# Local attention: the output product moves to the bank of v, the turned probabilities to the banks of the turned queries and keys

**Trace summary.** How to read it: one execution, slowest core, us unless ns; L and a number is a source line. 1 busy time by engine, 2 the same in 40 slices (tenths; PEclk the granted TensorE clock), 3 DMA queues, 4 the chain that set the end, 5 groups by cost and what they waited for, 6 DMA issues and landing times. The chain is left out here.

```text
span 3239.7 us, 51853 instructions
## 1 busy us (share of the span) xinstructions
PE 2844.2 (88%) x18128; PEld 1358.2 (42%) x18128; DVE 2311.4 (71%) x3159; ACT 1752.4 (54%) x3590; POOL 2070.9 (64%) x1562
## 2 busy tenths in 40 slices
PE   3899889889989577777768999999999999999698
PEld 2445445444544244445532333333333333333466
DVE  5776777677666277467557777777777777777587
ACT  3556656665665256446524555555555555555487
POOL 4788888888888455335424666666666666666332
PEclk8999999999999789889878999999999999999799
DMA  4000000000000211011000000000000000000000
GB/s 86 1 1 1 1 1 1 1 1 1 1 1 1 50 24 27 24 25 26 17 16 1 1 1 1 1 1 1 1 1 1 1 1 1 1 1 1 21 20 26
DMA packets 45811, 31.55 MB, mean 10 GB/s; under 512 B 24654, under 2 KB 38528, under 8 KB 45568
## 3 DMA queue, kind: packets, MB, share of 16 engines
q1 hardware_dynamic: 45568, 28.43, 3.8%
HBM read 17.94 MB, written 1.05 MB: 6 GB/s over the span
## 5 line engine op out<-in xcount | busy, mean ns | idle before, releaser
L1588 POOL TENSOR_TENSOR at_acc_pool<-at_acc_pool,at_pT 128x512 f32<-128x512 f32 x576 | 771.3, 1339 | 381.5 <-ACT at_pT L1461 362.2
L1461 ACT ACTIVATE at_pT<-ps 128x512 f32<-128x512 f32 x1024 | 556.2, 595 | 448.8 <-PE ps L1379 448.8
L627 POOL TENSOR_TENSOR at_acc<-at_acc,at_pT 128x512 f32<-128x512 f32 (+3 forms) x512 | 626.6, 1224 | 140.2 <-ACT at_pT L400 83.4
L1493 DVE TENSOR_REDUCE at_negm<-ps 128x1 f32<-128x2048 f32 x256 | 586.7, 2292 | 139.1 <-PE ps L1360 135.2
L1388 PE MATMUL ps<-at_pT,V 128*64 128x512 f32 x2048 | 495.9, 605 | 0.7 <-ACT at_pT L1461 0.7
L400 ACT ACTIVATE at_pT<-ps 128x512 f32<-128x512 f32 (+3 forms) x640 | 307.3, 533 | 244.5 <-PE ps L241 172.9
L499 DVE TENSOR_REDUCE at_negm<-ps 128x1 f32<-128x128 f32 (+15 forms) x256 | 325.4, 1281 | 102.7 <-PE ps L276 102.5
L1378 PE MATMUL ps<-at_q_hh,k_hl 128*128 128x512 f16 x1024 | 392.3, 383 | 0.6 <-ACT at_pT L1461 0.6
L1379 PE MATMUL ps<-at_q_ml,k_uh 128*128 128x512 f16 x1024 | 389.1, 380 | 0.0
L259 PE MATMUL ps<-at_pT,at_V 128*64 128x512 f32 (+3 forms) x1280 | 282.2, 544 | 0.6 <-ACT at_pT L400 0.6
L274 PE MATMUL ps<-at_k_hh,at_q_hl 128*128 128x512 f16 (+3 forms) x640 | 160.9, 350 | 83.2 <-DVE at_negm L499 82.0
(11 more groups left out here) (251 smaller groups left out, 5757.2 us busy)
## 6 DMA issues: line engine op xcount, KB each, us to landing
loc_vs<-loc_v SPq DMA_DIRECT2D x64, 128.0 KB, 2.3
moe_w<-L_ffn_w SPq DMA_DIRECT2D x16, 256.0 KB, 3.0
loc_wqkv<-L_ffn_wqkv SPq DMA_DIRECT2D x3, 768.0 KB, 5.3
wo<-L_attn_wo SPq DMA_DIRECT2D x2, 512.0 KB, 9.2
wq<-L_attn_Wq SPq DMA_DIRECT2D x2, 512.0 KB, 5.5
WoD<-L_attn_Wo SPq DMA_DIRECT2D x2, 512.0 KB, 6.0
out<-x SPq DMA_DIRECT2D x4, 256.0 KB, 2.3
loc_h<-xf SPq DMA_DIRECT2D x8, 127.0 KB
```

What stands on the lines that cost most here:

```text
L627: pool.tensor_tensor(mine[:, cols], first[:, cols], pT[(s + kt) % RING][:, cols], ALU.add).then_inc(added, 1)
L1461: nc.scalar.activation(pT[kt % RING][:], ps[:, ST + kt % 2, :], ACT.Exp).then_inc(probs_ready, 1)
L1493: nc.vector.tensor_reduce(negm[u % 2][:, m:m + 1], ps[:, MX:MX + 4, :].rearrange("p b n -> p (b n)"), AX_X, ALU.max, negate=True).then_inc ...
L1588: pool.tensor_tensor(mine[:], first[:], pT[b][:], ALU.add).then_inc(added["pool"], 1)
```

**Starting point.**

- median of 3 runs: 3244.12 us (3239.31 to 3250.0)
- the profiled execution: its time, its span: 3241.41 us, 3239.7 us
- mean granted PE clock, share of full speed: 0.954
- busy share of the span: PE, DVE, ACT, POOL: 88%, 71%, 54%, 64%
- a 13 us stretch of the local stage, 1194 to 1207 us: PE, DVE, ACT, POOL busy: 10.06, 9.17, 7.79, 6.61 us
- granted PE clock in that stretch: 0.87

**Reference program.**

```python
x = x + causal attention(layernorm(x))              # 2048 rows, C = 128, 16 heads
x = x + local(layernorm(x))                         # the part that the change touches
x = x + attention with one shared head of keys(layernorm(x))
x = x + 8 experts, 2 of them per row(layernorm(x))

def local(x):                                       # 2 layers, 8 heads of 64, windows of 64
    for l in range(2):
        q, k, v = split(shift_token(x) @ wqkv[l])   # 128 -> 3 * 512
        q, k = rotary_xpos(l2norm(q) * q_scale[l], l2norm(k) * k_scale[l])
        # each window of 64 queries sees its own keys and those of the window before
        p = softmax(mask(8 * q @ k.T))
        x = x + (p @ v) @ wo[l]
        h = layernorm(shift_token(x)) * ln_g[l] + ln_b[l]
        a, g = split(h @ w1[l] + b1[l])
        x = x + (a * gelu(g)) @ w2[l] + b2[l]
    return x
```

**Modification.** The product with wo is written to bank 2 (v), and waits for the copy of v out of it and for the residual sum of the tile before; the product for the next v waits for the residual sum that empties it. The turned probabilities are written to banks 3 and 4, after ACT has copied this step's turned queries and keys out of them. The waits that the old places needed go: that of the turn of queries and keys for the residual sum, and that of the scores for both copies of the turned probabilities (which the product with v in the same list waits for). In the feed-forward part the wait for the last residual sum comes one chunk earlier.

```diff
...
                         pe.wait_ge(qk_scaled, i * NT + j + 1)
                         if j >= 1:
                             pe.wait_ge(qT_out, i * NT + j)
-                        if j >= LAG_O - LAG_S + 1:
-                            pe.wait_ge(y_added, i * NT + j - (LAG_O - LAG_S))
                         flat = qk[j % RQ][:].rearrange("p a (k b) e -> p (a k) (b e)", b=2)
                         for m in range(LH):
                             mm = nc.tensor.transpose(ps[:, B_QT + m // 4, m % 4 * P:(m % 4 + 1) * P], flat[:, m, :], const["ident"][:])
...
                     j = tau - LAG_O
                     if 0 <= j < NT:
                         pe.wait_ge(p_scaled, i * NT + j + 1)
-                        if tau - 1 - LAG_S < NT:
-                            pe.wait_ge(probs_ready, i * NT + tau - LAG_S)
+                        pe.wait_ge(qT_out, i * NT + min(tau - LAG_S, NT - 1) + 1)
                         for m in range(LH):
-                            mm = nc.tensor.transpose(ps[:, B_S + m // 4, m % 4 * P:(m % 4 + 1) * P], probs[j % RP][:, m, :], const["ident"][:])
+                            mm = nc.tensor.transpose(ps[:, B_QT + m // 4, m % 4 * P:(m % 4 + 1) * P], probs[j % RP][:, m, :], const["ident"][:])
                         mm.then_inc(pT_turned, 1)
                     j = tau
                     if 0 <= j < NT:
                         ht = hT[:, j * P:(j + 1) * P]
                         if j > 0:
                             pe.wait_ge(v_out, i * NT + j)
+                        if j > LAG_O:
+                            pe.wait_ge(y_added, i * NT + j - LAG_O)
                         nc.tensor.matmul(ps[:, B_V, :], ht, wqkv[:, 2 * INNER:3 * INNER], start=True, stop=True).then_inc(v_ready, 1)
                     j = tau - LAG_O
                     if 0 <= j < NT:
...
                     j = tau - LAG_S
                     if 0 <= j < NT:
                         pe.wait_ge(qT_out, i * NT + j + 1)
-                        if tau - LAG_O >= 0:
-                            pe.wait_ge(pT_outA, i * NT + tau - LAG_O + 1)
-                            pe.wait_ge(pT_outB, i * NT + tau - LAG_O + 1)
                         if j >= 1:
                             pe.wait_ge(probs_ready, i * NT + j)
                         if j == 0:
...
                     j = tau - LAG_O
                     if 0 <= j < NT:
                         pe.wait_ge(o_out, i * NT + j + 1)
+                        pe.wait_ge(v_out, i * NT + min(tau, NT - 1) + 1)
+                        if j > 0:
+                            pe.wait_ge(y_added, i * NT + j)
                         for k in range(INNER // P):
-                            mm = nc.tensor.matmul(ps[:, B_QT, 0:C], oT[j % 2][:, k, :], wo[:, k, :], start=(k == 0), stop=(k == INNER // P - 1))
+                            mm = nc.tensor.matmul(ps[:, B_V, 0:C], oT[j % 2][:, k, :], wo[:, k, :], start=(k == 0), stop=(k == INNER // P - 1))
                         mm.then_inc(y_ready, 1)
 
                 for g in range(GROUPS + 1):
...
                         pe.wait_ge(hnT_out, i * GROUPS + g + 1)
                         for n, (c, w) in enumerate(HCH):
                             u = g * NCH + n
-                            if u == 1:
+                            if u == 0:
                                 pe.wait_ge(y_added, i * NT + NT)
                             for what, ready, freed in ((1, g_ready, g_out), (0, a_ready, hh_ready)):
                                 if u >= 2:
...
                     j = tau - LAG_O
                     if 0 <= j < NT:
                         act.wait_ge(pT_turned, i * NT + j + 1)
-                        nc.scalar.activation(pT[j % 2][:, 0:4, :], ps[:, B_S, :].rearrange("p (k n) -> p k n", n=P), ACT.Copy).then_inc(pT_outA, 1)
+                        nc.scalar.activation(pT[j % 2][:, 0:4, :], ps[:, B_QT, :].rearrange("p (k n) -> p k n", n=P), ACT.Copy).then_inc(pT_outA, 1)
                     j = tau
                     if 0 <= j < NT:
                         act.wait_ge(qk_ready, i * NT + j + 1)
...
                     j = tau - LAG_O
                     if 0 <= j < NT:
                         dve.wait_ge(pT_turned, i * NT + j + 1)
-                        nc.vector.tensor_copy(pT[j % 2][:, 4:8, :], ps[:, B_S + 1, :].rearrange("p (k n) -> p k n", n=P)).then_inc(pT_outB, 1)
+                        nc.vector.tensor_copy(pT[j % 2][:, 4:8, :], ps[:, B_KT, :].rearrange("p (k n) -> p k n", n=P)).then_inc(pT_outB, 1)
                     j = tau
                     if 0 <= j < NT:
                         w = wtab[:, :, j, :].unsqueeze(2)
...
                     j = tau - LAG_O
                     if 0 <= j < NT:
                         dve.wait_ge(y_ready, i * NT + j + 1)
-                        nc.vector.tensor_tensor(xf[:, j, :], ps[:, B_QT, 0:C], xf[:, j, :], ALU.add).then_inc(y_added, 1)
+                        nc.vector.tensor_tensor(xf[:, j, :], ps[:, B_V, 0:C], xf[:, j, :], ALU.add).then_inc(y_added, 1)
                 normed(1)
                 statistics(GROUPS - 1)
                 dve.wait_ge(stats_ready, i * NT + NT)
```

**Forecast.** It took a loop of waits through ACT, PE and DVE, with no engine full, to bound the local stage. 3244.1 - 6.7 + 2.2 = 3240 us, stated as 3241, range 3230 to 3257.

**After the run.** Run time went up by 0.84%.

The changed kernel took 3271.09 us (median of 5 runs, 3264.84 to 3275.05) against 3241.07 us of the kernel before on the same chip: a ratio of 1.0084, with a 95% interval of 1.0063 to 1.0105, 30 us slower. The profiled execution took 3265.3 us against 3241.41 us.

What follows compares the result with a forecast made beforehand.

Steps and rivals of the forecast that it cites:

- repeats about every 12.8 us: Steady part of the local stage: a loop of waits through ACT, PE and DVE, run by 24 of 32 tiles.
- the 0.28 that was forecast: Local-stage loop: the copy of the turned probabilities begins 0.28 us earlier a step; 24 steps give 6.7 us less.
- PE idles just before the probability turn: Changed kernel's local step: at the lower clock after the idle time, this turn takes 1.94 us instead of 1.08.
- the strongest way to the slower side: Lower clock at the probability turn: 0.58 us of loss a step, 16 us in all, time 3260 us; slower given 0.16.
- most of the removed wait of 63.7 us is not returned: PE's 26 waits for the residual sum go; of up to 2.5 us a step, ACT's copies leave 0.28 us.
- does not bind: Output product's new wait: the copy of v ends at 1204.43, 2.9 us ahead of the next step's old turn.
- The ends of the layers: At each layer's end two steps lose about 1.1 us each and one gains 1.1; both layers 2.2 us more.

**Why the prediction was wrong.**

It forecast 3241 us, no change within 0.3%, with 3230 to 3257 as range; the kernel took 3271.09 us, 30 us more than before.

**The main cause.** The turned probabilities share the banks of the turned queries and keys, so PE turns them only when ACT has copied queries and keys out. ACT's next copy of the probabilities then comes 5.4 us after the first exponential at best, where the old banks let it come at 4.15. That copy starts everything else in the loop, which keeps its 7.1 us in every kernel measured: a step is 12.55 us instead of 11.28 at full clock. With this part of the change alone, on the kernel before, it took 3264.59 us against 3241.39. With the other part alone (the output product in the bank of v) it took 3225.96. With PE kept at full clock by extra products in both designs it was 3261.03 us for the changed kernel and 3223.46 us for the one before, 37.6 us apart. In their traces, which are 39.4 us apart, the 24 steady steps make 302.9 - 271.5 = 31.4 us of it (at full clock in 22 of them), and the ends of the layers, where nothing was filled, 8.3 us. The wait of the turn comes with the shared banks, since the turned probabilities overwrite all that the copies still have to read. The Trainium skill, PSUM — Partial Sum Buffer, section "PSUM bank collisions raise a hardware error", goes further and says to guard PSUM by bank and quadrant with semaphores and not by address; no run here shows a collision.

**That the loop "repeats about every 12.8 us" in all 24 tiles: this failed.** It is the first step that failed, and the largest, 9.9 + 6.7 = 16.6 us. The prediction read one step and took it for all 24. In the trace of before 13 of 24 are 12.8 us and 10 are 11.3. In the long ones the q, k product ran at the lower clock and held the probability turn back, to start 4.1 to 4.6 us after the first exponential and end at 5.7 us, so that moving it behind the key copies, at 4.32, would gain 0.26 us a step, close to the 0.28 that was forecast. In the short ones the turn started at 3.05 us, wholly hidden beside the key copies, and moving it costs 12.55 - 11.28 = 1.27 us. With the turn at full clock that alone is 312.9 - 11.7 = 301.2 us for 24 steps (24 x 12.55) against 291.3, a loss of 9.9 us where 6.7 us of gain was forecast.

**That PE idles just before the probability turn, which then takes 1.94 us: it came true, and stood at nothing in the sum.** It was named as the strongest way to the slower side. Steps of the changed kernel are up to 13.43 us long for it; over 24 steps it makes 312.9 - 301.2 = 11.7 us in the trace, and filling the pause gave back 10 us in the medians (3271.09 to 3261.03), though only 3.3 us between the two spans, in part because the ends of the layers were longer. The forecast of 0.86 us a step for it was the right size for the 11 steps of 13.3 to 13.4 us. Even that way to the slower side, at 3260 us, fell 11 us short, as it too was set against steps of 12.8 us. The Trainium skill, TensorE: Matmul & The Clock Gate, section "HAM oscillation — how this bites in real kernels", tells of waits between groups of matmuls that let the clock fall, so that the next group starts at half rate. By that rule, the traces agree in part: the clock was 0.50 in a turn behind a pause of 3.12 us, but other turns behind such a pause took 1.06 us, nearly or wholly at full clock.

**That most of the removed wait of 63.7 us is not returned: right, but not for the reason given.** The prediction said that the gain is lost to ACT's copies. But with the wait kept and only its pause filled, the kernel before took 3223.46 us, about as little as with the wait taken away (3225.96 us). In both the granted clock is 1.00 where it was 0.91 before (over the same 124 us in the first, and over 118 us in the second). The wait cost 15 to 18 us, through the clock of the work behind it. The changed kernel gained this, and lost about 10 us again by the pause that it made ahead of the turn.

**The output product's wait for the copy of v "does not bind": wrong, but without cost.** The prediction set the end of that copy, 1204.43, against the next turn of queries and keys; the product that waits stood at 1203.54, 0.89 us ahead of it. With that move alone the product started 0.10 us behind the copy of v in nearly every step, so the wait does hold PE. It costs nothing because the residual sum behind it starts 11.17 us after the first exponential, as in the short steps of before, and every full step but the first of each layer took 11.27 to 11.28 us.

**The ends of the layers: the sign right, the size short.** 2.2 us more was forecast, and 0.6 + 3.0 = 3.6 us was found. The turns behind the key copies ran at 1.94 and 1.87 us in the first layer, which lost 0.6 us, and at 1.49 and 1.06 us in the second, which lost 3.0 us, so the lower clock does not explain the size; its cause stays open.

From medians, the difference of 30.0 us splits into 37.6 us between the two designs with PE's pause filled, less the 17.6 us that filling gave the kernel before, plus the 10.1 us that it gave the changed one. The three come to 30 us by construction, so this is a division of the loss and no check of it.

**What to carry to other kernels.**

Before pricing a change in a pipelined loop, list the length of every step and not of one: where they alternate, the hidden work of the short steps is what a new dependence exposes. A shared bank costs not by the wait that it adds on PE but by what it takes from beside another engine's work; ask which instruction starts the rest of the loop, and how early it can be in the best step. And when a wait of PE goes away, ask where its idle time goes. The lower clock costs what the work behind the pause grows by, less its slack: ahead of the turn of queries and keys and the long product it cost up to 1.54 us a step (12.82 against 11.28), and ahead of the probability turn alone up to 0.88 us (13.43 against 12.55).

**What was not expected of the hardware.**

A wait of PE for the residual sum, which sums to 63.7 us, cost nothing as a wait, and 8 products whose results nobody reads (1.90 us of PE a step) made the kernel 18 us faster, by holding the granted clock at 1.00 where it was 0.91. In the kernel before, the clock stayed at 1.00 through a pause of 2.5 us and fell behind it, to 0.61 over the next 4.3 us, in some steps, and behind a pause of 2.76 us it did not fall; in other steps it was the other way round. The changed kernel shows the same after pauses of 3.05 to 3.13 us: turns of 1.06 us, of 1.94 us and between. What picks the one or the other wasn't tested.
